# Cross attention loop two steps at a time, value bias moved behind the attention; delta recurrence: row products of the output on VectorE, summed behind the same chunk's solve

**Profiler page.** One profiled execution on the slowest core, in us unless ns is written; L12 is line 12 of the kernel. 1 busy time (PEld: TensorE's weight loads), 2 busy tenths in 40 slices (PEclk: granted clock), 3 DMA queues, 4 the chain that ended last, 5 costly groups with the idle time before them and its releaser, 6 DMA issues.

```text
span 614.9 us, 11602 instructions
## 1 busy us (share of the span) xinstructions
PE 418.3 (68%) x4846; PEld 252.0 (41%) x4846; DVE 419.0 (68%) x867; ACT 189.0 (31%) x351; POOL 194.4 (32%) x228
## 2 busy tenths in 40 slices
PE   5999999999996433287891790747948667313555
PEld 2666233333332122146671450634625435312552
DVE  6400877777732786642898559589898898985755
ACT  3111066666673001142775243211121111100101
POOL 4830020000000000000589726933675296153000
PEclk9655899999997585598996556565656656655667
DMA  6999910000006200000000000000000000000000
GB/s 234 256 287 173 186 41 2 2 1 3 2 1 252 91 1 0 1 1 0 2 3 1 2 1 0 3 1 1 3 1 2 3 1 1 2 0 0 2 0 9
DMA packets 9917, 24.14 MB, mean 39 GB/s; under 512 B 746, under 2 KB 5994, under 8 KB 9482
## 3 DMA queue, kind: packets, MB, share of 16 engines
q1 hardware_dynamic: 9866, 23.41, 14.1%
HBM read 16.59 MB, written 6.82 MB: 38 GB/s over the span
## 4 chain that ended last, share of the span: by engine, by line
PE 48%; DVE 39%; ACT 5%; issue 4%; POOL 4%; POOLq 0%; DVEq 0%; ACTq 0%
PE banks L687 7%; PE banks L673 6%; DVE Qf L1679 5%; PE banks L632 4%; PE banks L630 3%; PE banks L649 3%; DVE u1T L1664 3%; DVE wqk L1682 3%; PE banks L1024 3%; PE banks L1039 2%; PE banks L904 2%; PE banks L1002 2%; DVE arena L1673 2%; PE banks L1014 2%; PE banks L706 2%
## 5 line engine op out<-in xcount | busy, mean ns | idle before, releaser
L1338 DVE TENSOR_REDUCE mx<-banks 128x2 f32<-128x1024 f32 x64 | 77.2, 1222 | 53.3 <-PE banks L649 51.6
L1103 ACT ACTIVATE PT<-banks 128x512 f32<-128x512 f32 x128 | 76.5, 597 | 49.1 <-PE banks L673 44.9
L687 PE MATMUL banks<-PT,arena 128*32 128x128 f32 x1024 | 55.2, 284 | 1.2 <-ACT OT L1096 1.2
L673 PE MATMUL banks<-Qst,arena 128*128 128x256 bf16 x256 | 50.1, 277 | 3.9 <-DVE Qst L1353 3.9
L494 POOL TENSOR_TENSOR ctxT<-arena 128x256 f32<-128x256 f32 x16 | 11.6, 731 | 109.0 <-ACT arena L1163 108.3
L992 PE MATMUL banks<-cst,early 128*128 128x128 f32 x28 | 7.8, 434 | 46.1 <-DVE early L1673 46.1
L1039 PE MATMUL banks<-arena,cst 128*128 128x224 f32 (+1 forms) x64 | 16.2, 430 | 28.7 <-POOL arena L320 21.8
L1586 DVE SCALAR_TENSOR_TENSOR arena<-banks,wa1s,arena 128x254 f32<-128x254 f32 (+2 forms) x72 | 30.9, 474 | 4.4 <-ACT arena L1192 3.4
L478 POOL MEMSET arena<- 128x1280 f32 x1 | 1.2, 1170 | 102.7 <-PE banks L687 102.7
L687 PEld LDWEIGHTS banks<-PT,arena 128*32 128x32 f32 x1024 | 21.7, 108 | 27.6 <-issue 26.5
L310 POOL TENSOR_TENSOR arena<-arena 128x192 f32<-128x192 f32 x7 | 5.2, 744 | 78.6 <-DVE arena L1690 66.3
(11 more groups left out here) (376 smaller groups left out, 993.4 us busy)
## 6 DMA issues: line engine op xcount, KB each, us to landing
arena<-k_parts_dram SPq DMA_DIRECT2D x6, 768.0 KB
ctxT<-ctxT_dram SPq DMA_DIRECT2D x4, 512.0 KB, 6.2
arena<-ctx_dram SPq DMA_DIRECT2D x1, 2048.0 KB, 7.7
arena<-w_a_dram SPq DMA_DIRECT2D x1, 2048.0 KB, 12.3
k_parts_dram<-arena SPq DMA_DIRECT2D x4, 384.0 KB, 3.9
arena<-k_parts_dram SPq DMA_DIRECT2D x4, 384.0 KB
k_parts_dram<-arena SPq DMA_DIRECT2D x1, 1536.0 KB, 14.0
k_parts_dram<-arena SPq DMA_DIRECT2D x4, 256.0 KB, 3.9
```

The costliest lines, as they stand in the source:

```text
L673: m = pe.matmul(banks[:, 4 + n % 2, 256 * i:256 * (i + 1)], Kst[:, pair, SK * b + P * k:SK * b + P * (k + 1)], Qst[:, pair, :, b, :], star ...
L687: m = pe.matmul(banks[32 * j:32 * (j + 1), 6, 0:P], V0[:, v:v + 32], PT[:, n % 4, P * j:P * (j + 1)], start=(k == 0), stop=(k == KT - 1))
L1103: act.activation(PT[:, n % 4, :], banks[:, 4 + n % 2, :], ACT.Exp).then_inc(s["probs"], 1)
L1338: dve.tensor_reduce(mx[:, m // 8, 2 * (m % 8):2 * (m % 8) + 2], banks[:, 2 * (m % 2):2 * (m % 2) + 2, :], AX_X, ALU.max).then_inc(s["max_r ...
```

**Starting point.**

- measured, median of 3: 615.28 us
- profiled execution: 616.67 us, span 614.9 us
- mean granted TensorE clock: 0.709
- PE busy: 418.3 us (68%)
- DVE busy: 419.0 us (68%)
- ACT busy: 189.0 us (31%)
- POOL busy: 194.4 us (32%)
- chain that ended last: PE 48%, DVE 39%, ACT 5%, issue 4%, POOL 4%

**Task.**

```
# cross attention of layer 0 (heads of 8)
q = LN(x) Wq + bq;  k = ctx Wk + bk;  v = ctx Wv + bv
x = x + softmax(q k^T / sqrt(8)) v Wo + bo

# delta recurrence of layer 1, per head, token by token
err = S k_t - v_t
S = a_t * S - beta_t * outer(err, k_t)       # a_t: a decay for each row of S
o_t = S q_t
```

**Modification.**

- The value bias is no longer added by a one-row product after each product of the value projection; it is stored as a column and added when ScalarE copies the turned attention output (`attT`). The rows of a softmax sum to one, so this is the same sum.
- The attention loop goes two steps at a time: scores n, maxima, scores n+1, then the products with V of steps n-2 and n-1. The turn of the maxima stands at k = 12 of a group (it was at 15), the turn of the outputs at k = 4.
- In the delta recurrence VectorE makes the row products (`weigh_rows`, R = 1, 2, 3) for chunks 0 to 6 itself and sums rows and own block behind the same chunk's solve, ahead of the next right-hand side. GpSimd keeps `weigh_own`, which now comes first after the solve, then `np1`, then the rows of the chunk before (`finish_rows`). For the last chunk GpSimd keeps R = 1 and 2.

```diff
@@ -569,31 +569,34 @@
             pool.wait_ge(s["a1_gq"], 8)
             plink(own_weights(0))
             pool.wait_ge(s["a1_inv0"], 1)
+            def finish_rows(c):
+
+                pool.wait_ge(s["a1_sum"], c + 1)
+                plink(decay_rows(pool, c))
+                i = add_rows(pool, c)
+                if c >= 1:
+                    plink(i)
+                    pool.wait_ge(s["a1_skT_read"], c)
+                    i = add_state(pool, c)
+                i.then_inc(s["a1_o"], 1)
+
             for c in range(NC):
-                if c + 1 < NC:
-
-                    if c >= 1:
-                        pool.wait_ge(s["a1_rhs"], c)
-                    pool.tensor_tensor(np1.rearrange("p (b i) t -> p b i t", b=B),
-                                       preq[:, :, c + 1, 0:CH].rearrange("p (b i) t -> p b i t", b=B),
-                                       nb[:, :, None, CH * (c + 1):CH * (c + 2)].to_broadcast([P, B, 8, CH]), ALU.mult
-                                       ).then_inc(s["a1_np"], 1)
+                if c == NC - 1:
+                    finish_rows(c - 1)
                 pool.wait_ge(s["a1_u"], c + 1)
+                if c == NC - 1:
+                    weigh_rows(pool, c, 1)
+                    weigh_rows(pool, c, 2).then_inc(s["a1_pq"], 1)
+                    break
                 if c >= 1:
-
                     pool.wait_ge(s["a1_sum"], c)
-                    plink(decay_rows(pool, c - 1))
-                    i = add_rows(pool, c - 1)
-                    if c >= 2:
-                        plink(i)
-                        pool.wait_ge(s["a1_skT_read"], c - 1)
-                        i = add_state(pool, c - 1)
-                    i.then_inc(s["a1_o"], 1)
-                if c < NC - 1:
-                    weigh_own(pool, c)
-                for R in (1, 2, 3) if c < NC - 1 else (1, 2):
-                    i = weigh_rows(pool, c, R)
-                i.then_inc(s["a1_pq"], 1)
+                weigh_own(pool, c).then_inc(s["a1_pq"], 1)
+                pool.tensor_tensor(np1.rearrange("p (b i) t -> p b i t", b=B),
+                                   preq[:, :, c + 1, 0:CH].rearrange("p (b i) t -> p b i t", b=B),
+                                   nb[:, :, None, CH * (c + 1):CH * (c + 2)].to_broadcast([P, B, 8, CH]), ALU.mult
+                                   ).then_inc(s["a1_np"], 1)
+                if c >= 1:
+                    finish_rows(c - 1)
                 if c % 2 == 0 and c + 2 < NC:
 
                     invert(pool, plink, c // 2 + 1).then_inc(s["a1_inv"], 1)
@@ -627,10 +630,8 @@
                     pe.wait_ge(s["v_done"], c - 1)
                 for i in range(4):
                     k = 4 * c + i
-                    pe.matmul(banks[:, 4 + c % 2, P * i:P * (i + 1)], ctxT[:, P * k:P * (k + 1)], wx0[:, WX0["v"]],
-                              start=True, stop=False)
-                    m = pe.matmul(banks[:, 4 + c % 2, P * i:P * (i + 1)], cst[0:1, C["causal"]], wx0[0:1, WX0["bv"]],
-                                  start=False, stop=True)
+                    m = pe.matmul(banks[:, 4 + c % 2, P * i:P * (i + 1)], ctxT[:, P * k:P * (k + 1)], wx0[:, WX0["v"]],
+                                  start=True, stop=True)
                 m.then_inc(s["v_psum"], 1)
 
             def max_scores(m):
@@ -713,20 +714,22 @@
             turn_max(0)
             max_scores(9)
             keep_busy(2)
-            for n in range(N):
+            for n in range(0, N, 2):
                 g, k = divmod(n, KT)
                 score(n)
                 if n < 4:
-                    keep_busy(2, 7)
-                if n % 2 == 0 and n + AHEAD < N:
+                    keep_busy(4, 7)
+                if n + AHEAD < N:
                     max_scores((n + AHEAD) // 2)
-                if k == KT - 1 and g + 1 < NG:
+                score(n + 1)
+                if k == 12 and g + 1 < NG:
                     turn_max(g + 1)
-                if n >= 3:
-                    weigh(n - 3)
-                if k == 5 and g >= 1:
+                if n >= 2:
+                    weigh(n - 2)
+                    weigh(n - 1)
+                if k == 4 and g >= 1:
                     turn_out(g - 1)
-            for n in range(N - 3, N):
+            for n in range(N - 2, N):
                 weigh(n)
             turn_out(NG - 1)
 
@@ -1101,16 +1104,13 @@
                 if n >= 4:
                     act.wait_ge(s["pv"], n - 3)
                 act.activation(PT[:, n % 4, :], banks[:, 4 + n % 2, :], ACT.Exp).then_inc(s["probs"], 1)
-                if k == 2 and g >= 1:
+                if k == 1 and g >= 1:
                     copy_out(g - 1)
             copy_out(NG - 1)
 
-            def copy_attT(n):
-                act.wait_ge(s["attT_psum"], n + 1)
-                act.activation(attT[:, :, :].rearrange("p b t -> p (b t)"), banks[:, 7, P:3 * P], ACT.Copy
-                               ).then_inc(s["attT_ready"], 1)
-
-            copy_attT(0)
+            act.wait_ge(s["attT_psum"], 1)
+            act.activation(attT[:, :, :].rearrange("p b t -> p (b t)"), banks[:, 7, P:3 * P], ACT.Identity,
+                           bias=wx0[:, WX0["bv"]]).then_inc(s["attT_ready"], 1)
 
 
             copy_xT(1)
@@ -1692,9 +1692,12 @@
 
             def sum_output(c):
 
-                dve.wait_ge(s["a1_pq"], c + 1)
+                if c == NC - 1:
+                    dve.wait_ge(s["a1_pq"], c + 1)
                 for R in (1, 2, 3):
                     i = sum_rows(c, R)
+                if c < NC - 1:
+                    dve.wait_ge(s["a1_pq"], c + 1)
                 return i
 
             def read_state(c):
@@ -1729,9 +1732,6 @@
                     steps.settle()
                     link(dve.tensor_tensor(got, got, cumq[:, :, c, R, 0:4], ALU.mult))
                     link(dve.tensor_tensor(own, got, y[:, :, 4 * R:4 * R + 4], ALU.add))
-                    if R == 3 and c == NC - 1:
-                        sum_output(c - 1)
-                        sum_own(c - 1).then_inc(s["a1_sum"], 1)
                     i = own_block(c, R, own)
                     if R < 3:
                         link(i)
@@ -1752,8 +1752,13 @@
                                     banks[64:128, 2, :].rearrange("p (i l) -> p i l", i=4)).then_inc(s["a1_dut_dve"], 1)
                     if c >= 1:
                         read_state(c)
-                        sum_output(c - 1)
-                        sum_own(c - 1).then_inc(s["a1_sum"], 1)
+                    weigh_rows(dve, c, 1)
+                    weigh_rows(dve, c, 2)
+                    link(weigh_rows(dve, c, 3))
+                    if c >= 2:
+                        dve.wait_ge(s["a1_o"], c - 1)
+                    sum_output(c)
+                    sum_own(c).then_inc(s["a1_sum"], 1)
                     dve.wait_ge(s["a1_skT"], c + 1)
                     dve.wait_ge(s["a1_np"], c + 1)
                     link(dve.tensor_tensor(split(rhs), sk[:, 0], split(np1), ALU.mult))
```

More of the change, by code:

```diff
@@ L39 @@
                  ("head_in4", 4))
-WX0, WX0_N = columns(("q", P), ("k", P), ("v", P), ("o", P), ("bq", 1), ("bk", 1), ("bv", P), ("bo", P))
+WX0, WX0_N = columns(("q", P), ("k", P), ("v", P), ("o", P), ("bq", 1), ("bk", 1), ("bv", 1), ("bo", P))
 WA0, WA0_N = columns(("qkvb", 400), ("o", P), ("bb", H), ("bo", P), ("scale", P))
@@ L65, in perceiver_kernel @@
         ctxT = sb("ctxT", [P, B * SK])
-        early = sb("early", [P, WX0_N + WA0_N + WF0_N + WX1_N])
+        early = sb("early", [P, max(2496, WX0_N + WA0_N + WF0_N + WX1_N)])
         wx0 = early[:, 0:WX0_N]
@@ L69, in perceiver_kernel @@
         wf0 = early[:, WX0_N + WA0_N:WX0_N + WA0_N + WF0_N]
-        wx1 = early[:, WX0_N + WA0_N + WF0_N:]
+        wx1 = early[:, WX0_N + WA0_N + WF0_N:WX0_N + WA0_N + WF0_N + WX1_N]
         wa1s = sb("wa1s", [P, WA1S_N])
@@ L1907, in _layout @@
         "w_x0": cat(by_dim(g["L0_xattn_Wq"]).T, by_dim(g["L0_xattn_Wk"]).T, g["L0_xattn_Wv"].T, g["L0_xattn_Wo"].T,
-                    col(by_dim(g["L0_xattn_bq"])), col(by_dim(g["L0_xattn_bk"])), row(g["L0_xattn_bv"]), row(g["L0_xattn_bo"])),
+                    col(by_dim(g["L0_xattn_bq"])), col(by_dim(g["L0_xattn_bk"])), col(g["L0_xattn_bv"]), row(g["L0_xattn_bo"])),
         "w_a0": cat(g["L0_attn_Wq"].T, g["L0_attn_Wk"].T, g["L0_attn_Wv"].T, g["L0_attn_Wb"].T,
```

**Forecast.** It took TensorE to bound the value projection and attention loop, and VectorE's solves stretched beside GpSimd the recurrence, with TensorE's circle of about 21 us beneath. Sum: 20 + 4 + 18 + 5 = 47 us, so 568 us; range 552 to 586.

**Effect.** The kernel now needs 10.9% less time.

The kernel after took 549.32 us (median of 4 runs, 546.34 to 550.56) beside 615.38 us for the kernel before (median of 4, 614.71 to 617.18): a ratio of 0.8915, 95% interval 0.8875 to 0.8956. The profiled execution after has a span of 548.8 us.

A forecast was written before the change was run, and what follows sets the result against it.

The forecast's parts named there:

- The bias products cost 32 x 0.72 us, the real ones keep theirs; 20 us.: Value projection: removing all 32 one-row bias products saves 23 us, counted as 20 since the first ones ran faster.
- The key gathers will not be waited for, the maxima start at 41 us.: Before the attention loop: gathers for the first groups, issued by 28 us, let the maxima start at about 41 us unwaiting.
- The loop can gain 4 us.: Attention loop: TensorE busy 28.5 of 30 us, so only closer packing or a shorter wait at turns pays; 4 us.
- The periods of the recurrence shrink to 21 to 22 us, and the last solve and the means start sooner; 18 + 5 us.: Delta recurrence: seven periods of about 24 us become 21 to 22, 18 us in all; earlier end 5 us.
- GpSimd's products stretch VectorE's.: Delta recurrence: GpSimd's products after each solve stretch VectorE's small ops in the next; some 5 us a period mostly goes.
- The way to the other side, 622 us: Key gathers landing only at about 60 us, row products colliding 3 us a period more than freed; slower: chance 0.03.
- the 4 and 5 us of the other steps: Forecast gains of 4 us in the attention loop and 5 us at the end from last solve and means starting sooner.

**Why the forecast had the direction and missed the size.**

**The measured 66 us have three causes; the recurrence is the main one, and all three were priced too low.** The delta recurrence changed alone took 29.6 us off (585.7 us), the value bias moved alone 24.0 (591.3 us), the attention loop alone 13.8 (601.6 us); 23, 20 and 4 were forecast. In the recurrence GpSimd's row products no longer stand beside VectorE's solve: leaving just these products out of the kernel before took 14.7 us off, and what the rest of that part owes to each of its edits no run separates.

The mechanism that the forecast did not have is in the value projection. Before, one-row bias products alternated with the real ones, and the granted clock was 0.50 to 0.53 from 20 to 60 us although TensorE was busy 20.00 of every 20 us there. When the bias products were given 128 rows instead of one, and nothing else was changed, the clock stayed at 1.00, the stage took 14 us instead of 43, and the kernel fell from 615.3 to 587.6 us. So 27.7 us hung on the shape of these products and none on their number. The shape worked in two ways: at the full clock two pairs took 0.83 us with one row and 0.45 with 128, and the half clock made 1.45 of the 0.83.

The steps of the forecast, one by one:

- *The bias products cost 32 x 0.72 us, the real ones keep theirs; 20 us.* Wrong in its mechanism. The 0.72 us of both lines was a price at the half clock, and the clock of that stretch, 5 to 6 tenths on the page, stood in the profile. With the one-row products gone the real ones followed each other every 0.12 us where they had taken 0.36 each, and the value stage shrank from about 43 us to 8, not to 23. The wait for the key gathers hid part of this: the start of the attention loop moved by 27.8 us, not by 35. So the 20 us came as near as it did (24.0 alone) because two errors worked against each other, the price and the next step.
- *The key gathers will not be waited for, the maxima start at 41 us.* Wrong in both. They started at 33.6 us, and TensorE stood idle for more than 8 us before them, waiting for the gathered keys. The gathers are now the floor of this stretch: 33.6 us with the bias products gone, 33.8 us with 128-row bias products still there.
- *The loop can gain 4 us.* By the parts measured alone this is the largest miss, 9.8 of 20 us: the loop alone took 13.8 us off (601.55 us). That closer packing would pay was right. But a busy share of 95% (28.5 of 30 us) was read as if little but idle time could go, and busy time went too: a group of eight products with V occupied TensorE for 0.36 us and sixteen in a row for 0.58, so two steps went from 1.69 to 1.55 us with the same instructions, 9 us in all. In the whole kernel the loop lost 4.0 us of this gain, and two waits of 1.35 and 2.40 us stand in it that the loop alone does not show.
- *The periods of the recurrence shrink to 21 to 22 us, and the last solve and the means start sooner; 18 + 5 us.* The mechanism held and the sum was short: with this part alone the kernel took 585.7 us, 29.6 less. Six periods went from 25.0 to 22.25 us each, 16.7 us together, a little less than the 18 for seven periods. What was under-priced is the end, 12.4 us instead of 5. The last right-hand side to the end of the last solve took 18.0 us and now takes 12.0, since the sums of the chunk before (3.1 us) left it and GpSimd no longer ran beside it; and from there to the subtraction of the means it was 9.1 us and is 2.6, because GpSimd adds up the rows of the second-last chunk before that solve and TensorE's first 5.2 us of means run beside the solve, no longer behind it.
- *GpSimd's products stretch VectorE's.* Shown from both sides. With the row products left out VectorE's first row product of a solve went from 1752 to 534 ns and the kernel to 601.8 us; with unused products of the same volume put beside the solve of the new recurrence it went from 585.7 to 600.0 us. The products that VectorE took over have their price too: over the six whole periods a solve became 3.7 us shorter in the mean, and the way from its end to the next right-hand side 0.9 us longer, as 2.1 us of products came in and 1.7 us of idle time was there to take part of them.
- *The way to the other side, 622 us*, named two dangers. Gathers that land at 60 us: those that let the maxima start were in by 33.6 us, and a later one, which landed at 58.8 us, held the loop for 1.35 us. Row products that collide with GpSimd's ends of rows: they do, 3.03 us for the three where 2.07 would be clear of it, but this is 1 us a period against the 3.7 us by which the solves became shorter. The 622 does not follow from its own terms: seven periods of 3 us on 615 are 636, and the 4 and 5 us of the other steps leave 627.

How the end became shorter is read from the chain of waits (start us, us, what). The kernel before:

```profile
557.74 1.12 DVE arena L1690
...
559.74 1.63 POOL arena L310
...
561.44 1.18 POOL arena L315
...
563.48 5.19 PE banks L1039 x16
...
568.76 2.03 DVE arena L1771
```

and after:

```profile
499.49 0.43 DVE attT L1665
499.98 1.10 issue
501.08 0.42 DVE arena L1707
501.50 0.99 DVE arena L295
502.51 2.03 DVE arena L1776
```

GpSimd's additions and TensorE's 5.19 us of means have left the chain between the last solve and the subtraction (L1771, now L1776).

The Trainium skill, in "TensorE: Matmul & The Clock Gate", section "Part 1: The HAM clock gate (the "warmup" mystery)", says that the clock is throttled by default, that activity releases it, and that it is set by how busy TensorE has been. The trace before does not fit a reading of "busy" as the profile's busy time: 20.00 of 20 us busy at 0.50. Here the measurement decides: with one-row products alternating with full ones the granted clock fell to the lower level, and with 128-row ones in the same places it stayed at 1.00.

The Trainium skill, in "SBUF — State Buffer", section "SBUF: two separate sides", says that VectorE and GpSimd share a pair of ports as an exclusive lock held for a whole instruction, and that VectorE needs it for an operation with two inputs in SBUF. The traces agree: beside unused GpSimd products of about 1.19 us each, VectorE's two-input product of 0.42 us took 1.28 us, and its one-input reductions kept 0.42 us.

Not settled: what released the 2.40 us wait in the loop of the whole kernel; how the 4 to 5 us of the loop's gain that are not closer packing divide among the waits that went; and why one-row products lower the pace and the clock. By the parts measured alone 67.4 us are accounted for, against 66.1 of the whole, which is within the spread of the runs.

**What to carry to other kernels.**

Look at the granted clock of the very stretch that a removal is priced in. If it is at the lower level while the engine is busy, a removed instruction can be worth more than its own time, and the neighbours' prices don't hold; here giving a thin product all its rows was as good as removing it. Then ask what the next stage will wait for: here the key gathers took up part of the gain. Work on GpSimd that nobody waits for is not free when it runs beside two-input operations of VectorE on the critical path: put it where VectorE is waiting or reducing. And a busy share near one limits only what idle time can give; the order of the instructions can still shorten the busy time itself.

**What the runs showed of the hardware that was not expected.**

- One-row float32 products alternating with full ones: granted clock 0.50 to 0.53 at 100% busy. The same alternation with 128 rows: 1.00. The change of shape alone was worth 27.7 us of 615.
- The same alternation is slower at the full clock as well: two full and two one-row products took 0.83 us, four full ones 0.45.
- Adding useless rows beat removing the instruction: 587.6 us with 128-row bias products, 591.3 us with none, part of it (1.9 us) by the start of the loop. In the kernel with none TensorE was idle for 8 us before the maxima and entered them at the lower clock.
- Groups of eight 128x128 float32 products into four column strips took 0.36 us, sixteen in a row 0.58 us, not 0.72.
